# Layer 1's output kept transposed: batch norm, leaky step and residual of layer 2 in that layout, and layer 3's own rows through centered weights

**Profile.** How to read it: one execution, slowest core, us unless ns; L and a number is a source line. 1 busy time by engine, 2 the same in 40 slices (tenths; PEclk the granted TensorE clock), 3 DMA queues, 4 the chain that set the end, 5 groups by cost and what they waited for, 6 DMA issues and landing times.

```text
span 1052.4 us, 8140 instructions
## 1 busy us (share of the span) xinstructions
PE 967.1 (92%) x2659; PEld 462.1 (44%) x2659; DVE 756.1 (72%) x1107; ACT 220.1 (21%) x789; POOL 180.4 (17%) x116
## 2 busy tenths in 40 slices
PE   1646999999999999999999999999957899999996
PEld 0213444444444454555454444444423444444443
DVE  2134998888888777766777777777777977777771
ACT  0022655456541111111111000000014211011102
POOL 1308767787620000000000000000000000000000
PEclk9876999999999999999999999999988999999999
DMA  9999989999899888898888999999991499999900
GB/s 194 223 230 238 296 260 301 276 312 279 267 295 311 289 262 268 275 284 260 265 281 257 304 305 303 305 308 312 311 302 34 145 360 310 287 278 302 285 11 20
DMA packets 152362, 273.70 MB, mean 260 GB/s; under 512 B 6017, under 2 KB 23297, under 8 KB 152321
## 3 DMA queue, kind: packets, MB, share of 16 engines
q1 hardware_dynamic: 79584, 138.42, 44.7%
q10 hardware_dynamic: 72736, 134.77, 41.2%
HBM read 271.07 MB, written 2.10 MB: 260 GB/s over the span
## 4 chain that ended last, share of the span: by engine, by line
PE 85%; ACTq 5%; DVE 5%; DMA 3%; ACT 2%; issue 1%; DVEq 0%
PE agg L665 79%; DMA raw<-in_adj 3%; ACTq L288 3%; PE y L739 2%; DVE turned L505 2%; ACTq L293 1%; PE y_own L706 1%; PE y_own L755 1%; PE y L737 1%; DVE stats L550 1%; PE own_turned L694 1%; ACT projected L314 1%; PE agg L681 1%; ACTq L305 1%; ACTq L195 1%
## 5 line engine op out<-in xcount | busy, mean ns | idle before, releaser
L505 DVE STREAM_TRANSPOSE turned<-raw 128x1024 f32<-128x1024 f32 x512 | 623.8, 1235 | 259.7 <-PE agg L665 192.4
L665 PE MATMUL agg<-turned,odd 128*128 128x512 f32 x1024 | 451.8, 595 | 13.0 <-ACT odd L351 13.0
L665 PEld LDWEIGHTS agg<-turned,odd 128*128 128x128 f32 x1024 | 190.6, 191 | 235.3 <-issue 213.4
L665 PE MATMUL agg<-turned,even 128*128 128x512 f32 x512 | 234.1, 615 | 35.3 <-DMA even<-in_x 28.7
L665 PE MATMUL agg<-turned,projected 128*128 128x512 f32 x512 | 220.4, 592 | 0.0
L665 PEld LDWEIGHTS agg<-turned,even 128*128 128x128 f32 x512 | 99.6, 199 | 157.6 <-issue 143.6
L249 POOL TENSOR_TENSOR projected<-raw 128x1024 f32<-128x1024 f32 x64 | 149.0, 2365 | 86.8 <-ACT projected L314 49.1
L665 PEld LDWEIGHTS agg<-turned,projected 128*128 128x128 f32 x512 | 97.0, 190 | 121.0 <-issue 121.0
L314 ACT ACTIVATE projected<-projected 128x256 f32<-128x256 f32 x256 | 102.4, 402 | 17.2 <-DVE turned L505 13.7
L345 ACT ACTIVATE std<-var_eps 128x4 f32<-128x4 f32 x32 | 6.6, 206 | 235.2 <-DVE var_eps L557 235.1
L314 ACT ACTIVATION_READ_ACCUMULATOR projected<-projected 128x1 f32 x256 | 47.9, 187 | 0.0
(11 more groups left out here) (71 smaller groups left out, 314.1 us busy)
## 6 DMA issues: line engine op xcount, KB each, us to landing
raw<-in_adj ACTq DMA_DIRECT2D x126, 1024.0 KB, 15.2
raw<-in_adj SPq DMA_DIRECT2D x126, 1024.0 KB, 13.9
raw<-in_adj SPq DMA_DIRECT2D x16, 256.0 KB, 9.0
even<-in_x ACTq DMA_DIRECT2D x32, 64.0 KB, 12.8
out<-even SPq DMA_DIRECT2D x32, 64.0 KB, 13.7
normed_t<-in_L_gnn_beta ACTq DMA_DIRECT2D x8, 2.0 KB
normed_t<-in_L_gnn_W ACTq DMA_DIRECT2D x1, 128.0 KB
w<-in_L_gnn_kernel ACTq DMA_DIRECT2D x1, 64.0 KB, 18.0
```

Of the source, the lines that this page charges most:

```text
L505: nc.vector.transpose(turned[:, p % TURNED_RING].rearrange("p b (g r) -> p g b r", g=GROUPS), squares,).then_inc(pair_turned, 1)
L665: last = nc.tensor.matmul(agg[:, k % 2, :], operand_of(layer)[:, at, :], turned[:, p % TURNED_RING, b, :], start=n == 0 and b == 0, stop=n ...
```

**Timings so far.**

- time, median of 3 runs: 1053.46 us
- the profiled execution's own time, and its span: 1054.2 us, 1052.4 us
- busy share of the span: PE, DVE, ACT, POOL: 92%, 72%, 21%, 17%
- layer 2's last product ends, by the chain of waits: 776.67 us
- layer 3's first chunk: last two pairs begin: 828.42 and 831.61 us
- a later chunk of layer 3, from one L739 end to the next (837.82 to 867.51 us): 29.69 us
- granted TensorE clock, 778.00 to 790.40, then to 794.40, then to 800.00 us: 0.63, 0.50, 0.95
- L249 on POOL, add of 128x1024 float32, mean: 2365 ns
- L505 on DVE, a pair turned, mean: 1235 ns
- ACT_TABLE_LOAD in the whole span: 1, of 1283 ns

**Task.**

```python
def bn(x, A, W, b, gamma, beta):                       # layer 2
    h = A @ (x @ W) + b
    mean = jnp.mean(h, axis=0); var = jnp.mean((h - mean) ** 2, axis=0)
    h = gamma * (h - mean) * jax.lax.rsqrt(var + 1e-5) + beta
    return jnp.where(h >= 0, h, 0.2 * h)

def sage(h, adj, W_self, W_neigh):                     # layer 3
    deg = jnp.clip(jnp.sum(adj, axis=1, keepdims=True), 1.0)
    return h @ W_self + adj @ h / deg @ W_neigh

# x: 4096 x 128, adj: 4096 x 4096, all float32
x = layernorm(x + layer0(x, adj, ...))
x = layernorm(x + layer1(x, adj, ...))
x = layernorm(x + bn(x, adj, ...))
x = layernorm(x + sage(x, adj, ...))
```

**Change tried.** Layer 1's output, which layer 2's projection needs transposed anyhow, is kept transposed for all chunks in `even` (viewed as `even_t`) in place of a two-use tile. After batch norm's statistics ScalarE scales, shifts and takes the leaky step in one Prelu; GpSimd adds the residual in the transposed layout, in place in `even_t`; TensorE flips the sum to rows, in three PSUM banks in turn; statistics and normalization read these banks. Layer 3's own term is taken from `even_t`, which isn't normalized: `W_self` + identity is centered once by a matmul, and the row's 1/std is applied by ScalarE when it copies the product. Layer 3's `flip_own` and `copy_own` are gone. A pair of layer 3 is turned after the batch norm's factors in place of before them, and inside the loop a pair is turned between the variances and the factors.

```diff
@@ gpsimd
-            nc.gpsimd.tensor_tensor(w3_self[:, :], w3_self[:, :], ident[:, :], ALU.add).then_inc(self_made, 1)
+            nc.gpsimd.tensor_tensor(w3_self[:, :], w3_self[:, :], ident[:, :], ALU.add)
+            nc.gpsimd.tensor_scalar(center[:, :], ident[:, :], 1.0 / FEATURES, None, ALU.subtract).then_inc(self_made, 1)
+            for m in range(CHUNKS):
+                pool.wait_ge(leaky_done, m + 1)
+                nc.gpsimd.tensor_tensor(even_t[:, m, :], even_t[:, m, :], normed_t[:, m % 2, :],
+                                        ALU.add).then_inc(residual_added, 1)
@@ scalar
-                nc.scalar.activation(own_rows[:, :, :], y_own_rows, ACT.Copy).then_inc(own_rows_copied, 1)
+                for b in range(BLOCK_SET):
+                    at = BLOCK_SET * c + b
+                    done = nc.scalar.activation(own_rows[:, b, :], y_own_rows[:, b, :], ACT.Copy,
+                                                scale=self_rstd[:, at:at + 1])
+                done.then_inc(own_rows_copied, 1)
...
-                nc.scalar.activation(output_t[:, :], rows_turned[:, 0, :], ACT.Copy).then_inc(output_copied, 1)
+                nc.scalar.activation(even_t[:, c, :], rows_turned[:, 0, :], ACT.Copy).then_inc(output_copied, 1)
...
-                    act.wait_ge(rows_flipped, m - 1)
-                nc.scalar.activation(normed_t[:, m % 2, :], products[:, m, :], ACT.Identity, scale=bn_scale[:, 0:1],
-                                     bias=bn_shift[:, 0:1]).then_inc(scaled, 1)
+                    act.wait_ge(residual_added, m - 1)
+                nc.scalar.activation(normed_t[:, m % 2, :], products[:, m, :], ACT.Prelu, scale=bn_scale[:, 0:1],
+                                     bias=bn_shift[:, 0:1], alpha=SLOPE).then_inc(leaky_done, 1)
...
-            load(SLABS * CHUNKS * SAGE + 3)
             copy_agg(BATCHNORM, CHUNKS - 1)
...
             scale_products(0)
             scale_products(1)
+            load(SLABS * CHUNKS * SAGE + 3)
...
-                copy_own(SAGE, c)
                 copy_own_rows(c)
@@ vector
-            for n in range(TURNED_RING):
+            for n in range(TURNED_RING - 1):
                 turn(SAGE, 0, n)
             combine(BATCHNORM, CHUNKS - 1)
...
-            leaky(0)
-            leaky(1)
-            for m in range(CHUNKS):
-                e = CHUNKS * BATCHNORM + m
-                add_residual(m)
-                statistics(e)
-                variances(e)
-                if m + 2 < CHUNKS:
-                    leaky(m + 2)
-                factors(e)
+            turn(SAGE, 0, TURNED_RING - 1)
+            for m in range(CHUNKS):
+                dve.wait_ge(rows_flipped, m + 1)
+                statistics(BATCHNORM, m)
+                variances(BATCHNORM, m)
                 if m:
                     turn(SAGE, 0, TURNED_RING + m - 1)
+                factors(BATCHNORM, m)
             turn(SAGE, 0, PAIRS - 1)
@@ tensor
-                    last = nc.tensor.matmul(y_own[:, columns(b)], own_t[:, columns(b)], w3_self[:, :],
+                    last = nc.tensor.matmul(y_own[:, columns(b)], even_t[:, c, columns(b)], w3_self[:, :],
...
+            def center_self():
+                pe.wait_ge(self_made, 1)
+                pe.wait_ge(y_read, y_count(CONCAT, CHUNKS - 1))
+                nc.tensor.matmul(y[:, 0:FEATURES], center[:, :], w3_self[:, :], start=True, stop=True,
+                                 ).then_inc(self_centered, 1)
...
             def flip_products(m):
-                pe.wait_ge(leaky_done, m + 1)
-                if m >= 2:
-                    pe.wait_ge(residual_read, m - 1)
-                for b in range(BLOCK_SET):
-                    last = nc.tensor.transpose(rows_turned[:, m % 2, columns(b)], normed_t[:, m % 2, columns(b)], ident[:, :])
+                pe.wait_ge(residual_added, m + 1)
+                if m >= len(row_banks):
+                    pe.wait_ge(x_normed, CHUNKS * BATCHNORM + m - len(row_banks) + 1)
+                for b in range(BLOCK_SET):
+                    last = nc.tensor.transpose(row_banks[m % len(row_banks)][:, columns(b)], even_t[:, m, columns(b)],
+                                               ident[:, :])
...
-                        elif layer != BATCHNORM:
-                            flip_own(layer, c)
+                        elif layer == CONCAT:
+                            flip_own(c)
+                        elif layer == BATCHNORM and c == 1:
+                            center_self()
...
-            flip_products(0)
-            flip_products(1)
+            for m in range(len(row_banks)):
+                flip_products(m)
             for n in range(PAIRS):
                 multiply(SAGE, 0, n)
-                if n % 2 == 0 and n // 2 + 2 < CHUNKS:
-                    flip_products(n // 2 + 2)
-                if n == OWN_AT:
-                    flip_own(SAGE, 0)
+                m = n // 2 + len(row_banks)
+                if n % 2 == 0 and m < CHUNKS:
+                    flip_products(m)
```

More of the change, by code:

```diff
@@ L76, in gnn_layers @@
         products = odd[:, :, :].rearrange("p (c b) d -> p c (b d)", c=CHUNKS)
+        even_t = even[:, :, :].rearrange("p (c b) d -> p c (b d)", c=CHUNKS)
         agg_t = sbuf("agg_t", [P, CHUNK])
         own_t = sbuf("own_t", [P, CHUNK])
-        output_t = sbuf("output_t", [P, CHUNK])
         new = sbuf("new", [P, 2, BLOCK_SET, FEATURES])
@@ L93, in gnn_layers @@
         rstd = sbuf("rstd", [P, 2, BLOCK_SET])
+        self_rstd = sbuf("self_rstd", [P, BLOCKS])
         newton = sbuf("newton", [P, 2, BLOCK_SET])
@@ L112, in gnn_layers @@
         ident = sbuf("ident", [P, P])
+        center = sbuf("center", [P, P])
         fold = sbuf("fold", [P, QUADRANTS, QUAD])
@@ L131, in gnn_layers @@
         sums = psum("sums", [P, CHUNK])
+        row_banks = (rows_turned[:, 0, :], rows_turned[:, 1, :], own_turned[:, :])
         y_rows = y[:, :].rearrange("p (b d) -> p b d", b=BLOCK_SET)
@@ L172, in gnn_layers @@
         bn_var_ready, bn_std_ready, bn_ready = sem("bn_var_ready"), sem("bn_std_ready"), sem("bn_ready")
-        scaled, leaky_done, rows_flipped, residual_read = sem("scaled"), sem("leaky_done"), sem("rows_flipped"), sem("residual_read")
+        leaky_done, residual_added, rows_flipped = sem("leaky_done"), sem("residual_added"), sem("rows_flipped")
+        self_centered, self_placed = sem("self_centered"), sem("self_placed")
         vector_step = sem("vector_step")
@@ L179, in y_count, with scale_of, unnormed @@
             return CHUNKS * (layer - (layer == SAGE)) + c + 1
-        def own_count(layer, c):
-            return (0 if layer == CONCAT else CHUNKS) + c + 1
+        def scale_of(layer, c):
+            return self_rstd[:, chunk_blocks(c)] if layer == BATCHNORM else rstd[:, (CHUNKS * layer + c) % 2, :]
+        def unnormed(layer, c):
+            if layer == BATCHNORM:
+                return row_banks[c % len(row_banks)].rearrange("p (b d) -> p b d", b=BLOCK_SET)
+            return new[:, (CHUNKS * layer + c) % 2, :, :]
         def free_slab(engine, i):
@@ L350, in normalize, with copy_own @@
                 for b in range(BLOCK_SET):
-                    done = nc.scalar.activation(output_of(layer)[:, BLOCK_SET * c + b, :], new[:, e % 2, b, :],
-                                                ACT.Identity, scale=rstd[:, e % 2, b:b + 1],
+                    done = nc.scalar.activation(output_of(layer)[:, BLOCK_SET * c + b, :], unnormed(layer, c)[:, b, :],
+                                                ACT.Identity, scale=scale_of(layer, c)[:, b:b + 1],
                                                 bias=minus_mean[:, e % 2, b:b + 1])
                 done.then_inc(x_normed, 1)
[L356 to L360, removed]
+            def copy_own(c):
+                act.wait_ge(own_flipped, c + 1)
+                if c > 0:
+                    act.wait_ge(y_done, y_count(CONCAT, c) - 1)
                 nc.scalar.activation(own_t[:, :], own_turned[:, :], ACT.Copy).then_inc(own_copied, 1)
@@ L366, in copy_own_rows @@
                     act.wait_ge(y_read, y_count(SAGE, c) - 1)
-                nc.scalar.activation(own_rows[:, :, :], y_own_rows, ACT.Copy).then_inc(own_rows_copied, 1)
+                for b in range(BLOCK_SET):
[3 more added lines that the diff above has]
+                done.then_inc(own_rows_copied, 1)
             def copy_output(c):
                 act.wait_ge(output_flipped, c + 1)
-                if c > 0:
-                    act.wait_ge(projected_done, c)
-                nc.scalar.activation(output_t[:, :], rows_turned[:, 0, :], ACT.Copy).then_inc(output_copied, 1)
+                nc.scalar.activation(even_t[:, c, :], rows_turned[:, 0, :], ACT.Copy).then_inc(output_copied, 1)
             def copy_projected(c):
@@ L384, in scale_products, with place_self @@
                 if m >= 2:
-                    act.wait_ge(rows_flipped, m - 1)
```

(75 more changed lines are left out.)

**Effect.** The kernel now needs 1.1% less time.

The changed kernel takes 1040.74 us (median of 4 runs, 1040.53 to 1042.32) where the kernel before takes 1053.39 us (4 runs, 1050.64 to 1054.96): ratio of the means 0.9886, 95% interval 0.9863 to 0.9909, so 12.7 us less. The profiled execution took 1040.55 us with a span of 1038.8 us.

A forecast was written before the change was run, and what follows sets the result against it. The prediction took TensorE to bound nearly the whole span: 1053.5 less 11.5 us up to the end of layer 3's first chunk and 3.1 us for later chunks' flips gives about 1039 us, range 1033 to 1046.

The forecast's parts named there:

- TensorE is the bound: TensorE bounds nearly the whole span; it stops between layer 2's last product and layer 3's first, then once in each step.
- 3.1 forecast from seven flips: Layer 3's later chunks: the 0.44 us flip of own rows goes from seven chunks, saving 3.1 us.
- The eight steps come every 5.80 us: Between layers 2 and 3: each of eight steps takes 5.80 us while TensorE waits for ScalarE's normalized rows.
- The round falls: Eight steps: without 0.81 scaling, 0.69 leaky step and 0.59 residual, 5.80 becomes 3.7 us on VectorE; TensorE needs 3.5 to 3.9.
- the 11.5 forecast: Layer 3's first chunk should end near 822 instead of 833.4 us, 11.5 us saved.
- The first product comes 3 us earlier: Start of layer 3: first product near 787.5 instead of 790.50 us, 3 us earlier.
- The first round still loses about 2 us: First step: the pair turned before step 1's factors waits for the half-clock first product (3.75 us), losing about 2 us.
- The residual leaves VectorE: Start-up and eight steps: 0.59 us of residual leaves VectorE; at start-up a GpSimd add of about 1.2 us enters.
- The way to slower: ScalarE's Prelu and Sqrt need separate tables: two 1.28 us loads a step, step about 6.9, kernel about 1058 us; slower 0.03.

**Why the sum came out near, and which term was mis-sized.**

The main cause of the 12.7 us is that ScalarE's scaling takes the leaky step too. In the kernel before each of the first six of the eight steps between layer 2 and layer 3 was one series on VectorE, which waited for ScalarE's scaling (0.81 us) and then did the leaky step (0.69 us) of a later step, all ahead of the factors that the normalization needs. The kernel before with this one edit takes 1046.0 us against 1053.6. Its round (from one step to the next) falls from 5.80 to 4.49 us, and the stretch from layer 2's last product to layer 3's first own product (`h @ W_self` of its first 512 rows) from 53.95 to 46.67 us, where the whole change has 45.10. The second cause is the 0.44 us flip of own rows, which TensorE no longer does in layer 3's later chunks: put back, it costs 3.0 us there; left out beside the Prelu, it saves 3.0. The kernel before with both, Prelu and no flips in the later chunks, takes 1043.2 us, 10.4 less than without the two.

Point by point:

- *TensorE is the bound, stopped in one stretch of those that the change touches, and what is taken off it in later chunks counts in full.* Right. From the first own product to the end the trace is 2.80 us shorter, for 3.1 forecast from seven flips.
- *The eight steps come every 5.80 us in the kernel before.* Read too widely. Three of the intervals between steps are of 5.80 us; the last two, in whose rounds no scaling and no leaky step is left, are of 4.49 (from 819.43 us to the rows below), which is also its round with the Prelu alone. TensorE in the kernel before:

```profile
823.92 1.96 PE L665 MATMUL agg<-turned,odd 128*128 128x512 f32 x4 [0.38 <-ACT odd L351]
...
828.42 1.96 PE L665 MATMUL agg<-turned,odd 128*128 128x512 f32 x4 [0.38 <-ACT odd L351]
```

- *The round falls because scaling, leaky step and residual leave VectorE's series: 5.80 to 3.7 us on VectorE, with 3.5 to 3.9 for TensorE.* The direction is right, but the round came out longer, at 4.31 us. This is the step that failed: GpSimd's add was priced as its own 1.2 us on the way (measured 1.26 us), and its hold on VectorE was put at nothing. While it runs, one operation of 128x4 values takes 1.06 us in place of 0.16, in four rounds and (1.22 us) once at the start. With VectorE's scratch in PSUM instead of SBUF, under the same adds, the operation takes 0.17 us, the round is 3.87 us and the stretch 42.92 us, so that by the traces the stall cost 2.2 us. The saving in the stretch is then 11.0 us, near the 11.5 forecast; with the stall it is 8.9. The Trainium skill, in "SBUF — State Buffer", section "SBUF: two separate sides", describes a port pair that VectorE and GpSimd share as an exclusive lock, which a VectorE operation with two SBUF inputs takes against a GpSimd operation that reads SBUF. The traces agree, since the stretched operation ends with the add (800.31 and 800.29 us) and the one with an operand in PSUM isn't stretched.
- *The first product comes 3 us earlier.* It comes 2.0 us earlier, at 11.84 us in place of 13.83 after layer 2's last product. The terms that the forecast names (a pair of 1.25, a leaky step of 0.69 and a residual of 0.59 gone, an add of 1.2 put in) come to 1.3 us and not to 3. Against the 3 us, most of the missing microsecond is the same stall, once: 1.22 us for an operation of 0.16. With the scratch in PSUM the first product comes at 11.12 us; 0.7 us are won back, and the product then stands behind a flip that waits for an add. What the named terms leave out is the scaling and leaky step of a later step, which stood ahead of the first factors in the kernel before:

```profile
786.32 0.81 ACT normed_t L386
787.15 0.69 DVE normed_t L614
```

- *The first round still loses about 2 us, as the turn ahead of its factors waits for a first product at half clock.* Right: VectorE waits 3.83 us for TensorE there, and TensorE then 1.68 us for the rows. The four records took 3.51 us: the granted clock was 0.50, the lower of TensorE's two levels (1.2 GHz), from 786.5 to 788.0 us, after nothing but twelve flips since layer 2's last product, and 1.00 from 790.4 us on.
- *The residual leaves VectorE (0.59 us a step) as part of the gain.* Not borne out: with the add on VectorE in the same layout the kernel takes 1042.5 us, not told apart from 1040.7, and the stretch is 0.8 us shorter, not longer. In a round VectorE saved 0.65 us by the move and lost 0.9 by the stall. (With the add on VectorE TensorE also waited 1.98 us at a flip, its granted clock then fell to 0.50 once more, and eight records took 5.29 us in place of 3.65, so the stretch says little of what the place of the add alone is worth.)
- *The way to slower was a table load at each change between Prelu and Sqrt.* It didn't come: the changed kernel has two loads, as the kernel before has, both in layer 0. Of those the forecast counted one; the other stands under the Sqrt's line, outside the rows that the page shows. The Trainium skill, in "ScalarE: Activation LUTs", section "Table sets: the hidden batching unit", says that cheap functions, such as relu and identity, stand in every table set. No load beside eight Prelus between Sqrts is in line with that if Prelu is counted among them.

The total of 1039 lay 1.7 us under the 1040.7 measured although the stretch missed by 2.7, and that is in part luck: the 8.9 and 2.8 us of the traces make 11.7 of the 12.7 us, and the last microsecond is no larger than the differences between executions ahead of layer 2's last product (774.72 to 779.51 us). Between the Prelu alone and the whole change the stretch differs by 1.6 us. The first chunk's own flip is 0.46 of it, as the stretch grew by that when the flips were put back. Which of the other edits (the residual in the other layout, the third bank, the pair turned while the root is taken, the own product without a wait for a copy) hold the rest is left open; the start has no share in it (11.79 and 11.84 us).

Taken back to VectorE in the changed kernel, the leaky step costs more than its 0.7 us a step: the kernel takes 1050.8 us and the stretch 54.11, 9.0 more than without that edit and as long as before. Three rounds of 5.08 us explain 2.3 of these 9.0 us and the start 1.4; the other 5.3 arise in the first two steps, where TensorE stands 3.32 us at a flip that waits for the residual, with ready work behind it in its order, and then works on at a granted clock of 0.50, so that eight records take 5.67 us in place of 3.65. So the gain of the Prelu isn't a fixed sum; it depends on where in the series the step stood and on the clock that TensorE is granted behind its waits.

**What to carry to other kernels.**

Where an engine that isn't the bottleneck feeds it in a short series between two stages, price the series by its round, waits for other engines included, and look first for a step that another instruction can take along for nothing: the leaky step in the scaling freed 1.3 us a round for 0.7 us of work. Before handing an elementwise add to GpSimd, look at what VectorE does at the same time: here a small operation of it with two operands in SBUF waited out the whole add (1.06 us in place of 0.16), and scratch in PSUM avoided that (0.17 us). A flip taken from a TensorE that never idles was worth its full time (0.44 us a chunk, 29.69 to 29.25 us). And a wait of TensorE can cost more than itself: in two runs here the eight records behind one took 5.67 and 5.29 us at a lower granted clock, in place of 3.65.

**What the runs showed of the hardware.**

- A GpSimd add of 128x512 float32 from SBUF (1.26 us) held a VectorE operation of 128x4 values with two SBUF operands until its end (1.06 to 1.24 us in place of 0.16), and left alone the same operation with one of its operands in PSUM (0.17 us).
- ScalarE's Prelu with scale and bias takes what Identity takes (mean 800 ns for 128x512 in both kernels), and eight of them between Sqrts brought no further table load.
- The same add in VectorE, 128x512 float32 in SBUF, takes about half of GpSimd's time (0.65 to 0.68 us for 1.26).
- With the residual on VectorE, TensorE's granted clock went back to 1.00 from 789 to 792 us and then, after a wait of 1.98 us, was at 0.50 again from 793 to 795 us; eight records of 128x512 took 5.29 us there, and 3.60 at 1.00.
